# Written-out instruction orders for the first and the last beats of a four-layer graph kernel

## The edit

The second part no longer takes all beats from the per-beat lists. Beats 0 to 5 and beats 15 to 21 have lists of their own for each engine, with entries (group, name, n) in the order of execution; beats 6 to 14 go on as before. Every step is still done once. In the first lists steps of groups 0 to 3 alternate; in the last lists the third attention of group 12, for example, comes after the first attention of group 15. In the first part the norms of the first groups stand in front of `high_h` in place of `r`, and the masks of group 0 move from turn 47 to the end of turn 49, those of group 1 into the first list. The lists of the other engines are cut here.

```diff
@@ -70,7 +70,7 @@
 
 PE_EARLY = [(48, "end", "transpose", 0, 0), (48, "end", "transpose", 0, 1), (48, "end", "values", 0, 0)]
 ACT_EARLY = [
-    (39, "r", "normalise", 0, 0), (41, "r", "normalise", 0, 1), (43, "r", "normalise", 0, 2), (45, "r", "normalise", 0, 3),
+    (39, "high_h", "normalise", 0, 0), (41, "high_h", "normalise", 0, 1), (43, "high_h", "normalise", 0, 2), (45, "high_h", "normalise", 0, 3),
     (48, "end", "copy_x", 0, 0),
 ]
 DVE_EARLY = [
@@ -78,8 +78,8 @@
     "pads", 1, 1), (12, "low_h", "pads", 0, 2), (13, "low_h", "pads", 1, 2), (14, "low_h", "pads", 0, 3),
     (15, "low_h", "pads", 1, 3), (36, "low_h", "statistics", 0, 0), (38, "low_h", "statistics", 0, 1), (40,
     "low_h", "statistics", 0, 2), (42, "low_h", "statistics", 0, 3), (46, "low_h", "pads", 2, 0), (46,
-    "low_h", "pads", 2, 1), (47, "low_h", "pads", 2, 2), (47, "low_h", "pads", 2, 3), (47, "end", "masks",
-    0, 0), (48, "end", "masks", 0, 1)
+    "low_h", "pads", 2, 1), (47, "low_h", "pads", 2, 2), (47, "low_h", "pads", 2, 3), (49, "end", "masks",
+    0, 0)
 ]
 POOL_EARLY = [(37, "end", "deviation", 0, 0), (39, "end", "deviation", 0, 1), (41, "end", "deviation", 0, 2), (43, "end", "deviation", 0, 3)]
 
@@ -111,7 +111,145 @@
     (1, "transpose_s", 0), (3, "transpose_p", 4), (4, "transpose_s", 1), (2, "mix_heads", 2),
     (2, "mix_heads", 3), (1, "scores", 0), (3, "mix", 1), (1, "scores", 1), (1, "transpose_p", 0),
 ]
-OLDEST = 6
+FIRST_BEATS = 6
+LAST_BEAT = 15
+PE_FIRST = [
+    (2, "transpose", 0), (0, "transpose_s", 0), (1, "values", 0), (3, "transpose", 0), (1, "transpose_s", 0),
+    (0, "scores", 0), (2, "values", 0), (0, "scores", 1), (0, "transpose_p", 0), (1, "scores", 0), (0, "scores",
+    2), (0, "transpose_p", 1), (2, "transpose_s", 0), (3, "values", 0), (0, "scores", 3), (0, "transpose_p", 2),
+    (1, "scores", 1), (3, "transpose_s", 0), (0, "transpose_p", 3), (1, "transpose_p", 0), (0, "mix_heads", 0),
+    (1, "scores", 2), (0, "mix_heads", 1), (0, "mix_heads", 2), (2, "scores", 0), (1, "transpose_p", 1), (0,
+    "mix_heads", 3), (1, "scores", 3), (2, "scores", 1), (1, "transpose_p", 2), (3, "scores", 0), (1,
+    "transpose_p", 3), (2, "transpose_p", 0), (2, "scores", 2), (1, "mix_heads", 0), (1, "mix_heads", 1), (0,
...
+    "transpose_s", 1), (3, "mix_heads", 2), (3, "mix_heads", 3), (4, "scores", 0), (2, "mix", 1), (4, "scores",
+    1), (4, "transpose_p", 0),
+]
+PE_LAST = [
+    (10, "scores", 5), (13, "scores", 2), (13, "transpose_p", 1), (10, "transpose_p", 5), (13, "scores", 3),
+    (12, "transpose", 1), (13, "transpose_p", 2), (10, "mix", 2), (12, "edge_scores", 0), (12, "edge_scores",
+    1), (13, "transpose_p", 3), (12, "edge_scores", 2), (11, "transpose", 2), (12, "edge_scores", 3), (14,
+    "transpose", 0), (11, "values", 1), (14, "values", 0), (12, "transpose_p", 4), (13, "mix_heads", 0), (14,
+    "transpose_s", 0), (11, "transpose_s", 1), (13, "mix_heads", 1), (13, "mix_heads", 2), (13, "mix_heads", 3),
+    (14, "scores", 0), (12, "mix", 1), (11, "scores", 5), (14, "scores", 1), (14, "transpose_p", 0), (14,
+    "scores", 2), (11, "transpose_p", 5), (14, "transpose_p", 1), (14, "scores", 3), (13, "transpose", 1), (11,
+    "mix", 2), (14, "transpose_p", 2), (13, "edge_scores", 0), (13, "edge_scores", 1), (13, "edge_scores", 2),
+    (13, "edge_scores", 3), (15, "transpose", 0), (14, "transpose_p", 3), (15, "values", 0), (14, "mix_heads",
+    0), (15, "transpose_s", 0), (14, "mix_heads", 1), (14, "mix_heads", 2), (14, "mix_heads", 3), (15, "scores",
+    0), (13, "transpose_p", 4), (15, "scores", 1), (15, "transpose_p", 0), (15, "scores", 2), (15,
+    "transpose_p", 1), (15, "scores", 3), (13, "mix", 1), (15, "transpose_p", 2), (14, "transpose", 1), (15,
+    "transpose_p", 3), (14, "edge_scores", 0), (15, "mix_heads", 0), (15, "mix_heads", 1), (15, "mix_heads", 2),
+    (15, "mix_heads", 3), (14, "edge_scores", 1), (14, "edge_scores", 2), (13, "transpose", 2), (14,
+    "edge_scores", 3), (12, "transpose", 2), (13, "values", 1), (14, "transpose_p", 4), (12, "values", 1), (15,
+    "transpose", 1), (14, "mix", 1), (13, "transpose_s", 1), (15, "edge_scores", 0), (15, "edge_scores", 1),
+    (15, "edge_scores", 2), (15, "edge_scores", 3), (12, "transpose_s", 1), (15, "transpose_p", 4), (13,
+    "scores", 5), (14, "transpose", 2), (15, "mix", 1), (12, "scores", 5), (14, "values", 1), (13,
+    "transpose_p", 5), (14, "transpose_s", 1), (12, "transpose_p", 5), (13, "mix", 2), (12, "mix", 2), (15,
+    "transpose", 2), (14, "scores", 5), (15, "values", 1), (15, "transpose_s", 1), (14, "transpose_p", 5), (15,
+    "scores", 5), (14, "mix", 2), (15, "transpose_p", 5), (15, "mix", 2),
+]
+ACT_FIRST = [
+    (0, "copy_values", 0), (0, "copy_s", 0), (1, "copy_x", 0), (0, "high_rows", 0), (1, "copy_values", 0), (1,
+    "copy_s", 0), (1, "high_rows", 0), (2, "copy_x", 0), (0, "scale", 0), (2,
+    "copy_values", 0), (0, "scale", 1), (0, "exponential", 0), (1, "scale", 0), (2, "copy_s", 0), (3, "copy_x",
+    0), (0, "scale", 2), (0, "exponential", 1), (2, "high_rows", 0), (3, "copy_values", 0), (3, "copy_s", 0),
...
+]
+ACT_LAST = [
+    (9, "exponential", 5), (11, "copy_x", 1), (11, "scale_x", 0), (10, "normalise", 2), (12, "scale", 3), (11,
+    "copy_edge", 0), (10, "copy_x", 2), (12, "exponential", 2), (13, "copy_x", 0), (11, "leaky", 4), (12,
...
+    "high_rows", 1), (12, "exponential", 5), (15, "normalise", 2), (15, "copy_x", 2), (14, "scale", 5), (15,
+    "copy_values", 1), (15, "copy_s", 1), (15, "high_rows", 1), (14, "exponential", 5), (15, "scale", 5), (12,
+    "normalise", 3), (15, "exponential", 5), (13, "normalise", 3), (14, "normalise", 3), (15, "normalise", 3),
+]
+DVE_FIRST = [
+    (0, "low_rows", 0), (0, "expand", 0), (1, "masks", 0), (1, "low_rows", 0), (0, "maxima", 0), (1, "expand",
+    0), (0, "maxima", 1), (0, "maxima", 2), (2, "low_rows", 0), (2, "expand", 0), (1, "maxima", 0), (0,
+    "maxima", 3), (2, "masks", 0), (3, "masks", 0), (3, "low_rows", 0), (1, "maxima", 1), (1, "maxima", 2), (2,
...
+]
+DVE_LAST = [
+    (9, "inverse", 2), (9, "divide", 2), (11, "join", 1), (9, "statistics", 3), (12, "maxima", 3), (11, "join",
...
+    5), (12, "statistics", 3), (15, "low_rows", 1), (15, "expand", 1), (15, "maxima", 5), (14, "inverse", 2),
+    (13, "statistics", 3), (14, "divide", 2), (14, "statistics", 3), (15, "inverse", 2), (15, "divide", 2), (15,
+    "statistics", 3),
+]
+POOL_FIRST = [
+    (1, "bias", 0), (2, "bias", 0), (0, "bias", 0), (0, "residual", 0), (0, "deviation", 1), (0, "scale_x", 1),
+    (0, "scale_x", 2), (0, "scale_x", 3), (1, "residual", 0), (3, "bias", 0), (1, "deviation", 1), (1,
...
+]
+POOL_LAST = [
+    (9, "deviation", 3), (13, "bias", 0), (12, "residual", 0), (12, "deviation", 1), (14, "deviation", 0), (11,
...
+    "scale_x", 3), (15, "residual", 0), (15, "deviation", 1), (15, "scale_x", 1), (15, "scale_x", 2), (15,
+    "scale_x", 3), (14, "deviation", 2), (15, "deviation", 2), (12, "deviation", 3), (13, "deviation", 3), (14,
+    "deviation", 3), (15, "deviation", 3),
+]
@@ -355,14 +493,17 @@
         def tiles(tile):
             return tile.rearrange("p x (g n) -> p (x g) n", g=G)
 
-        def part_2_beats(engine, order, step, early):
+        def part_2_beats(engine, first, order, last, step):
 
             groups = SETS * NZ
-            done = [entry[2:] for entry in early]
-            for beat in range(groups + OLDEST):
+            for group, name, n in first:
+                step(name, n, group % NZ, group // NZ)
+            for beat in range(FIRST_BEATS, LAST_BEAT):
                 for age, name, n in order:
-                    if 0 <= beat - age < groups and (name, n, beat - age) not in done:
+                    if 0 <= beat - age < groups:
                         step(name, n, (beat - age) % NZ, (beat - age) // NZ)
+            for group, name, n in last:
+                step(name, n, group % NZ, group // NZ)
 
         def part_1_turns(engine, order, step, early, step_2):
 
@@ -998,7 +1139,7 @@
                     last.then_inc(e_ready[Z], 1)
 
             part_1_turns(pe, PE_TURN, turn_step, PE_EARLY, step)
-            part_2_beats(pe, PE_ORDER, step, PE_EARLY)
+            part_2_beats(pe, PE_FIRST, PE_ORDER, PE_LAST, step)
 
 
 _INS = ['x', 'adj', 'L0_gnn_weight', 'L0_gnn_w_ih', 'L0_gnn_w_hh', 'L0_gnn_b_ih', 'L0_gnn_b_hh', 'L1_gnn_W',
```

More of the change, by code:

```diff
@@ L113 @@
 ]
-OLDEST = 6
+FIRST_BEATS = 6
[8 more added lines that the diff above has]
+    "transpose_p", 3), (2, "transpose_p", 0), (2, "scores", 2), (1, "mix_heads", 0), (1, "mix_heads", 1), (0,
+    "transpose", 1), (1, "mix_heads", 2), (1, "mix_heads", 3), (0, "edge_scores", 0), (0, "edge_scores", 1), (2,
+    "transpose_p", 1), (0, "edge_scores", 2), (0, "edge_scores", 3), (2, "transpose_p", 2), (3, "scores", 1),
+    (2, "scores", 3), (0, "transpose_p", 4), (1, "transpose", 1), (3, "transpose_p", 0), (0, "mix", 1), (1,
```

(106 more changed lines are left out.)

## The program it belongs to

```python
x = _layernorm(x + _L0_gnn_ref(x, adj, ...))   # 3 rounds of aggregate and GRU cell
x = _layernorm(x + _L1_gnn_ref(x, adj, ...))   # attention of 4 heads, softmax, adj == 1
x = _layernorm(x + _L2_gnn_ref(x, adj, ...))   # 4 edge types choose among 4 score matrices
x = _layernorm(x + _L3_gnn_ref(x, adj, ...))   # attention of 1 head, adj > 0

# _L1: f = x W.T + b; logits = leaky(s_src[i] + s_dst[j]); probs = softmax(where(adj, logits, -9e15)); probs @ f
# _L2: e_k = leaky((x * a_k) @ x.T); alpha = e_k where adj == k; softmax(alpha) @ x
```

## The kernel as it stood

| what | value |
|---|---|
| time, median of 3 runs | 706.35 us (705.62 to 707.17) |
| profiled execution, its own time | 705.91 us |
| span of the profile | 704.2 us |
| PE busy | 655.5 us, 93% |
| PE weight loads, PEld | 560.4 us, 80% |
| DVE busy | 515.4 us, 73% |
| ACT busy | 498.9 us, 71% |
| POOL busy | 260.5 us, 37% |
| PE's part of the chain that ended last | 76% |

### One profiled run, no edit

One profiled execution on the slowest core, in us unless ns is written; L12 is line 12 of the kernel. 1 busy time (PEld: TensorE's weight loads), 2 busy tenths in 40 slices (PEclk: granted clock), 3 DMA queues, 4 the chain that ended last, 5 costly groups with the idle time before them and its releaser, 6 DMA issues.

```text
span 704.2 us, 11769 instructions
## 1 busy us (share of the span) xinstructions
PE 655.5 (93%) x4282; PEld 560.4 (80%) x4313; DVE 515.4 (73%) x1078; ACT 498.9 (71%) x1036; POOL 260.5 (37%) x391
## 2 busy tenths in 40 slices
PE   5999999999999999986889999999999999999763
PEld 3778777878787866664789999999999999999752
DVE  5588888989797988794367677677777686777452
ACT  3676766767676778764557778987788877788542
POOL 0122222212122342220444566555565645665520
PEclk9999999999999999997999999999999999999995
DMA  5303030303030302000000001111011100000000
GB/s 131 91 0 90 1 91 0 90 2 90 0 90 1 82 9 60 1 15 16 0 16 17 20 12 31 32 31 32 2 31 31 31 16 16 2 17 16 16 15 30
DMA packets 45577, 22.45 MB, mean 32 GB/s; under 512 B 3152, under 2 KB 45520, under 8 KB 45520
## 3 DMA queue, kind: packets, MB, share of 16 engines
q1 hardware_dynamic: 44304, 21.70, 11.2%
q10 hardware_dynamic: 1216, 0.00, 0.1%
HBM read 17.51 MB, written 4.19 MB: 31 GB/s over the span
## 4 chain that ended last, share of the span: by engine, by line
PE 76%; DVE 11%; ACT 7%; issue 2%; POOL 2%; DMA 0%; SPq 0%; DVEq 0%; ACTq 0%; POOLq 0%
PE bank_b L996 4%; PE bank_a L996 4%; PE bank_a L969 4%; PE bank_a L842 4%; PE bank_b L969 3%; PE bank_a L845 3%; PE bank_a L843 3%; PE bank_b L842 3%; PE bank_b L845 3%; PE bank_b L843 3%; PE bank_a L956 3%; PE bank_b L956 3%; PE bank_a L960 2%; PE bank_b L960 2%; ACT x L573 2%
## 5 line engine op out<-in xcount | busy, mean ns | idle before, releaser
L465 POOL TENSOR_TENSOR zh<-z_g,h_t 128x512 f32<-128x512 f32 x32 | 41.1, 1284 | 151.0 <-ACT z_g L552 151.0
L783 DVE TENSOR_REDUCE top<-score 128x4 fp32r<-128x512 f32 x96 | 65.2, 679 | 40.4 <-ACT score L610 22.0
L482 POOL TENSOR_TENSOR rstd<-ve,minus_half 128x4 f32<-128x4 f32 x64 | 68.0, 1062 | 0.0
L498 POOL TENSOR_TENSOR x<-x_t,x 128x512 f32<-128x512 f32 x16 | 20.5, 1279 | 110.8 <-DVE x_t L792 110.8
L540 ACT CAST h_hi<-h_t 128x512 fp32r<-128x512 f32 x32 | 19.8, 619 | 50.2 <-DVE h_t L715 50.2
L465 POOL TENSOR_TENSOR zh<-z_g,x_t 128x512 f32<-128x512 f32 x16 | 20.7, 1292 | 92.7 <-ACT z_g L552 92.7
L488 POOL TENSOR_TENSOR prob_t<-x_t,edge_a_c 128x512 f32<-128x512 f32 x48 | 48.6, 1040 | 4.2 <-ACT x_t L578 3.8
L477 POOL TENSOR_SCALAR ve<-stats 128x4 f32<-128x4 f32 x64 | 13.6, 212 | 69.8 <-DVE stats L745 67.3
L549 ACT ACTIVATE n_g<-npre,b_ih_c 128x512 f32<-128x512 f32 x48 | 34.8, 726 | 0.0
L715 DVE TENSOR_TENSOR h_t<-nzn,zh 128x512 f32<-128x512 f32 x48 | 33.2, 692 | 1.6
L718 DVE TENSOR_TENSOR h_lo<-h_t,h_hi 128x512 fp32r<-128x512 f32 x32 | 22.2, 693 | 16.4 <-ACT h_hi L540 16.2
(11 more groups left out here) (232 smaller groups left out, 2222.2 us busy)
## 6 DMA issues: line engine op xcount, KB each, us to landing
x_in<-in_x SPq DMA_DIRECT2D x8, 512.0 KB, 4.2
typ_in<-in_adj SPq DMA_DIRECT2D x8, 512.0 KB, 5.5
y_all<-in_x SPq DMA_DIRECT2D x8, 512.0 KB, 6.6
typ_in<-in_adj SPq DMA_DIRECT2D x16, 256.0 KB, 3.0
out_x<-score SPq DMA_DIRECT2D x16, 256.0 KB, 2.2
w_raw<-in_L_gnn_w_ih SPq DMA_DIRECT2D x1, 192.0 KB, 2.9
w_raw<-in_L_gnn_weight SPq DMA_DIRECT2D x1, 192.0 KB, 3.0
w_raw<-in_L_gnn_w_hh SPq DMA_DIRECT2D x1, 192.0 KB, 3.2
```

The source lines that it names most:

```text
L465: nc.gpsimd.tensor_tensor(zh[:, X, :], z_g[:, X, :], old[:, X, :], ALU.mult).then_inc(zh_ready[X], 1)
L482: nc.gpsimd.tensor_tensor(rstd[:, Z, n, :], ve[:, Z, n, :], minus_half[:, :], ALU.pow).then_inc(inverse, 1)
L783: V.tensor_reduce(top[:, Z, n, :], g4(score[:, Z, n % H, :]), AX.X, ALU.max).then_inc(top_ready[Z], 1)
```

## Measured

Run time went down by 3.3%.

The kernel takes 683.54 us (median, 681.37 to 684.62), before 706.36 us; the ratio is 0.9673 [0.9646, 0.9700], so 3.3% faster. The profiled execution has a span of 682.9 us against 704.2 us. PE is busy for 651.2 us, now 95% of the span.

A forecast was written before the change was run, and what follows sets the result against it. TensorE was taken to set the pace where the change acts, full in the middle but not at its ends. 706.35 - 9 (opening) - 7 (tail) - 0.5 (early norms) gives about 690 us, 8 times in 10 between 681 and 699.

The forecast's parts named there:

- TensorE is full in the middle: Middle of the second part: TensorE is full there, so whatever the two ends give back should reach the finish undiminished.
- Opening: Start of the second part: masks moved back and steps of groups 1 to 3 interleaved win 9 us.
- upper limit of 13 us: Start of the second part: TensorE's idle time plus estimated slow-clock time, 13 us to win at most.
- Tail: End: last group's attention falls from 22.0 to about 14 us, deferred work adds about 1 us; 7 us won.
- Early norms: First part: the early norms fill a wait of ScalarE, winning 0.5 us.
- The strongest other way: Tail: three deferred last stages queue before the last group's, eating 17.7 us against 9 won; near 715 us; slower 0.05.

## Review

### Why the prediction held, and which of its terms were mis-sized

The main cause: the change fills TensorE where the pipeline of groups fills up and drains, and the middle hands the lead on unchanged. The first lists with the masks alone took 8.5 us (5.9 to 11.2) off, the last lists alone 12.6 us (10.0 to 15.3), the early norms alone 2.7 us (0.8 to 4.5). The three ratios multiplied, 0.9879 x 0.9821 x 0.9962, give 0.9665, and the whole change measured 0.9673: the parts add up.

- **TensorE is full in the middle, so what the ends give back reaches the finish.** Right. From the division that ends the first attention of group 3 to that of group 13 it is 213.96 us before and 214.17 us after, and 214.01 to 214.16 us in the four kernels with a part of the change or with idle matmuls added.

- **Opening, 9 us forecast.** Right in size: 8.4 us from the last tanh of the first part to the division of group 3, and 1.05 us ahead of it from the masks. The 9 us were taken out of an upper limit of 13 us and not worked out, so that the size fits this well is in part luck. The first group's own way from its expanded scores to the division was not shortened (18.7 us, before 17.0); groups 1 to 3 were moved into its gaps, and their divisions came 11 to 16 us earlier. In the stretch from 317 to 334.5 us TensorE's idle time fell from 6.2 to 0.5 us, and the granted clock rose from 0.71 to 0.91; no run separates the two.

- **Tail, 7 us forecast.** Right way, too small: 10.1 us from the division of group 13 to the end (11.7 us with the last lists alone). The term was made of 8 us won in the last group's attention and 1 us lost behind it to deferred work. The attention got 4.3 us shorter, 17.7 us and not the 14 us that I took, and began 1.7 us sooner, 6.0 us together. The granted clock was 1.00 in this stretch before (634 to 658 us) and 0.90 after, so this gain is order and not clock; with the last lists alone and the clock at 1.00 the attention took 16.2 us. Behind it nothing was lost and 4.1 us were won. The two errors have opposite signs and cancel in part. The second is the step that failed in this term: I took the 46.5 us behind the last group's division as fixed latency, though it contains TensorE steps at the lower clock. In the kernel before, the granted clock over the last 12 us is 0.50, which is the 1.2 GHz level; the last mix takes 2.09 us. With the deferred stages of groups 12 to 14 between the last group's steps, the clock stays at the upper level until after the last mix, which takes 1.16 us. That this is the clock and not the order was shown by 23 idle matmuls put into the old order: from the last layer norm but one of the last group to the end, 22.9 us fell to 20.2 us, against 20.3 us with the change, and the time by 2.7 us (1.3 to 4.1). For the 1.5 us won between the division and that norm no run separates order from clock; the granted clock from 664 to 668 us was 0.57 before, and 1.00 throughout that stretch after.

  The Trainium skill, "TensorE: Matmul & The Clock Gate", Part 1 ("What's actually happening"), says that the slow clock is the default state and that activity releases it; the trace agrees: in the 2 us ahead of the last mix the granted clock was 0.50 in the kernel before and 1.00 with the idle matmuls.

- **Early norms, 0.5 us forecast.** The mechanism was right, the size was not: with the norms alone moved, the first part got 3.6 us shorter. I weighed only where the norm goes (a wait of ScalarE for the new state, 1.55 us long) and not where it came from. In front of `r`, the sigmoid of the reset gate, a norm of 1.65 us held back what VectorE waited 1.52 us for, and the turn took 7.34 us against 5.99 us. Three of the four early norms gave back some 1.35 us each in this way; the turn of the other took 6.90 us instead of 6.22, as ScalarE has no such wait there. The time fell by 2.7 us with the norms alone, and the forecast 0.5 us lies outside the interval.

- **The sum.** 16.5 us were forecast, 22.8 us measured, within the stated range of 681 to 699 us near its lower end. In the two timelines the norms won 3.1 us more than their term, the tail 3.1 us and the opening with the masks 0.5 us. Against this, the middle gave back 0.2 us, and the profiled execution of the kernel after lost 1.7 us early in the first part, where the instructions are the same: the granted clock from 17 to 23 us was 0.50, and 0.80 in that of the kernel before. That leaves the 21.3 us between the two spans.

- **The strongest other way, 715 us.** It had the deferred last stages of three groups queue up in front of the last group's and eat 17.7 us. They did not: from the last group's division to the end 42.5 us passed, against 46.5 us before, and the whole tail was 10.1 us shorter.

### What to carry to other kernels

A beat list that is right for a full pipeline leaves TensorE empty while the pipeline fills and drains; there give the next groups' steps, and deferred steps of earlier ones, to the gaps of the one group whose chain decides, and count the slow clock in those gaps as a cost of its own. When an instruction is moved out of a queue, price the place that it leaves as carefully as the one that it takes: look for who waited for its successor. Work within a full middle changes nothing about a lead, so the two ends can be judged apart and added up.

### What the hardware showed that was not expected

- The clock fell twice in the old tail although TensorE never stood still for long in one piece. Between 655 and 684 us its longest idle stretch was 1.9 us. Yet the granted clock, read in windows of 2 us, was 0.63 and 0.52 from 664 to 668 us, after TensorE had been busy for 2.3 us of the 6 us from 658 us on; it was 1.00 again until 684 us, 0.75 in the next window and 0.50 from 686 us on. Where the clock falls also differs between executions with the same order in the tail: with the first lists alone the tail of the profiled execution was at a lower clock for longer, and 3.4 us longer.

- In the kernel after the clock fell once while TensorE was busy. It was 0.50 from 624 to 626 us and 0.65 in the next window of 2 us, after TensorE had been idle for 0.1 us of the 12 us from 612 us on; in the 3.5 us before, it ran 32 matmuls of 33 columns, the mix of an attention. With the last lists alone, the same order at the same place kept 1.00, and no run shows what made the difference.

- VectorE's two steps behind the last tanh got slower in the kernel after. The timeline there:

```profile
312.69 4.63 POOL L633 TENSOR_TENSOR x<-x,b_row 128x512 f32<-128x512 f32 x3
313.16 1.35 DVE L852 TENSOR_TENSOR nzn<-nz_g,n_g 128x512 f32<-128x512 f32 x1 [1.01 <-ACT n_g L690]
...
314.55 1.64 DVE L856 TENSOR_TENSOR h_t<-nzn,zh 128x512 f32<-128x512 f32 x1
```

They take 1.35 and 1.64 us; in the kernel before the same two steps take 0.68 and 0.69 us. All the while GpSimd runs the three bias additions that the first list put there. So `h_t`, which TensorE waits for, comes some 1.6 us later than it could: of the time that the masks gave up in front of it this much was spent again, and TensorE's wait for it is 2.5 us where it was 3.1 us. The Trainium skill, "GPSIMD Engine Reference", Specifications, says that GpSimd shares its SBUF interfaces with VectorE and contends with VectorE instructions that have two SBUF inputs; both steps have two. The trace agrees, but no run here took the additions away.
